# A ViT block on one core: both norms by broadcast rows of 1/std, centring folded into weights, new orders

### What does this kernel compute?

```python
h = patches @ W.T + b + pos                        # (64, 196, 256), 768 -> 256
n = layernorm(h)                                   # (x - mean) / sqrt(var + 1e-5), no affine part
attn = softmax(causal((n @ qk) @ n.T / 16))
h = h + attn @ n @ ov
n = layernorm(h)
prev = shift_by_one_token(n)                       # zero for the first token
r = sigmoid((mu_r * n + (1 - mu_r) * prev) @ W_r.T)
k = (mu_k * n + (1 - mu_k) * prev) @ W_k.T
out = h + r * (relu(k) ** 2 @ W_v.T)
```

### What was edited?

Centring: the columns of `qk` and `ov` are centred in the prologue (and `qk`'s rows, with 1/16 folded in), so that the first norm needs 1/std alone; 1/2 is folded into W_v. 1/std of a token (for the second norm also -mean/std) is stored to DRAM and loaded as a row on all 128 partitions; VectorE multiplies the channel layout by it. h2 itself is turned to channels, scaled and shifted in PSUM. The result is formed by channel and written so, the host reorders it. The PE transposes of `xn` (first norm) and of `gate` are gone; those of h, P and the second norm's tile (now `h2`) remain. A pair's r and k products come one step later (s-3), its last product at s-4; PSUM buffers, buffers in SBUF (`patH`, `hT` doubled) and the lists of all engines are new, `WARM` remains in the prologue only.

```diff
-WARM = {(0, "Z"): 28, (1, "X6"): 12, (2, "X6"): 16, (STEPS, "Y5"): 6, ... }
+FIRST, PEELED, UNROLL = -1, 5, 2
+LAST = STEPS + 3
+WARM = 28
...
 @block.sync
+            def spread_x(a):
+                    sp.wait_ge(s_rstd["X"], a.times(1, 1))
+                    sp.dma_start(lineX[k].rearrange("j (t p) -> p j t", p=TT), rstdX[:].unsqueeze(1),
+                                 allow_slow_non_contiguous=True).then_inc(s_line["X"][k], 16)
+                    sp.wait_ge(s_line["X"][k], a.times(8, 16 - 8 * k))
+                    sp.dma_start(rowX[:], lineX[k].to_broadcast([128, PAIR])).then_inc(s_row["X"][k], 16)
+            def step(s):
+                spread_x(s)
+                store(s + -4)
+                spread_y(s + -1)
...
 @block.gpsimd
+            def step(s):
+                for c in range(DC):
+                    xk_low(s + -3, c)
+                for c in range(DC):
+                    result(s + -4, c)
+                for c in range(DC):
+                    xr_low(s + -3, c)
+                if (s + 2).exists() and s.off + 2 != 0:
+                    patches_low(s + 2)
+                rstd_y(s + -1)
+                for c in range(DC):
+                    kk_low(s + -3, c)
+                rstd_x(s + 1)
...
 @block.scalar
-    normed (L326): xn of tokens 0, 1
+            def square(a, c):
+                    act.activation(kk[:, c, :], kk[:, c, :], ACT.Square).then_inc(s_kk, 1)
+            def previous(a, c, rest, o, s_mixed, s_done):
+                    act.activation(by_image(o[:, c, :]), shifted(c)[:, :, 0:T], ACT.Copy, scale=rest[:, c:c + 1]
+                                   ).then_inc(s_done, 1)
+            def load(a):
+                    act.dma_start(pix[a.side()][:], src).then_inc(s_pix[a.side()], 16)
...
 @block.vector
-    normed (L487): xn of tokens 2, 3; res (L539); kk (L576); dif (L598); exp_bias (L625)
+            def xn(a, c):
+                    dve.tensor_tensor(psA[:, c, 0:PAIR], hT[k][:, c, :], rowX[:], ALU.mult).then_inc(s_xn, 1)
+            def x2_scaled(a, c):
+                    dve.tensor_tensor(tokens, tokens, by_image(rowY[k][:, 0, :]), ALU.mult).then_inc(s_x2a, 1)
+            def x2_shifted(a, c):
+                    dve.tensor_tensor(tokens, tokens, by_image(rowY[k][:, 1, :]), ALU.add).then_inc(s_x2b, 1)
...
 @block.tensor
+            def step(s):
+                embeds(s + 1, 0, range(PC))
+                project_kv(s + -4, 0)
+                project_kv(s + -4, 1)
+                turn_exp(s + -1, 0)
+                project_k(s + -3, 0)
+                turn_h2(s + -2, 0)
+                turn_exp(s + -1, 1)
+                embeds(s + 1, 1, range(3))
+                turn_h2(s + -2, 1)
+                embeds(s + 1, 1, range(3, PC))
+                attention(s + -1, 0)
+                attention(s + -1, 1)
+                project_k(s + -3, 1)
+                project_q(s, 0)
+                by_token(s + 1, 0)
+                project_q(s, 1)
+                by_token(s + 1, 1)
+                values(s, 0)
+                values(s, 1)
+                project_r(s + -3, 0)
+                scores(s, 0)
+                scores(s, 1)
+                project_r(s + -3, 1)
```

More of the change, by code:

```diff
@@ L45 @@
 MASKED = -(2.0 ** 126)
[L46 to L60, removed]
+FIRST, PEELED, UNROLL = -1, 5, 2
+LOOPED = (STEPS - 3 - PEELED) // UNROLL * UNROLL
+LAST = STEPS + 3
+WARM = 28
 class At:
@@ L187, in block_kernel @@
         s_rstd = {v: sem(f"rstd_done{v}") for v in "XY"}
[L188 to L200, removed]
+        s_shift = sem("shift_done")
+        s_line = {v: [sem(f"line{v}_stored{k}") for k in range(2)] for v in "XY"}
+        s_row = {v: [sem(f"row{v}_loaded{k}") for k in range(2)] for v in "XY"}
+        s_xn, s_xnh, s_xnl = sem("xnT_done"), sem("xnT_high"), sem("xnT_low")
+        s_q, s_qh, s_ql = sem("q_pe"), sem("q_high"), sem("q_low")
+        s_v, s_vh, s_vl = sem("values_pe"), sem("values_high"), sem("values_low")
+        s_sc, s_max, s_exp, s_inv = sem("scores_pe"), sem("neg_max_done"), sem("exp_done"), sem("inverse_done")
+        s_x6, s_pth, s_ptl = sem("expT_pe"), sem("expT_high"), sem("expT_low")
+        s_av, s_h2 = sem("attention_pe"), sem("h2_done")
+        s_y2, s_h2T, s_x2a, s_x2b = sem("h2T_pe"), sem("h2T_copied"), sem("x2T_scaled"), sem("x2T_shifted")
+        s_pr, s_pk, s_xr, s_xk = sem("prev_r_done"), sem("prev_k_done"), sem("xr_done"), sem("xk_done")
         s_xrh, s_xkh, s_xrl, s_xkl = sem("xr_high"), sem("xk_high"), sem("xr_low"), sem("xk_low")
-        s_tanh, s_relu, s_kk, s_kkh, s_kkl = (
-            sem("tanh_done"), sem("relu_done"), sem("square_done"), sem("square_high"), sem("square_low"))
-        s_gated, s_sum = sem("gated"), sem("result")
+        s_r, s_tanh = sem("r_pe"), sem("tanh_done")
+        s_k, s_relu, s_kk, s_kkh, s_kkl = (
+            sem("k_pe"), sem("relu_done"), sem("square_done"), sem("square_high"), sem("square_low"))
+        s_kv, s_gated, s_sum = sem("kv_pe"), sem("gated"), sem("result")
         s_out = [sem(f"stored{k}") for k in range(2)]
@@ L211, in schedule, with pair_number @@
             prologue()
-            for s in range(PEELED):
-                step(At(s), s)
+            for s in range(FIRST, PEELED):
+                step(At(s))
             with eng.Fori(0, LOOPED, UNROLL) as base:
                 for j in range(UNROLL):
-                    step(At(PEELED + j, base), PEELED + j)
-            for s in range(PEELED + LOOPED, STEPS + LAST):
-                step(At(s), s)
+                    step(At(PEELED + j, base))
+            for s in range(PEELED + LOOPED, LAST + 1):
+                step(At(s))
+        def pair_number(a):
+            n = a.times(1)
+            if a.base is not None:
+                n = nc.s_assert_within(n, 0, STEPS - 1, skip_runtime_bounds_check_because=
+                                       "the loop's steps are at least 4 from either end")
+            return n
         @block.sync
@@ L229, in prologue @@
                 sp.dma_start(pix[1][:], x[1]).then_inc(s_pix[1], 16)
[L231 to L246, removed]
+            def spread_x(a):
+                if a.exists():
+                    k = a.side()
+                    sp.wait_ge(s_rstd["X"], a.times(1, 1))
[3 more added lines that the diff above has]
+                    sp.dma_start(rowX[:], lineX[k].to_broadcast([128, PAIR])).then_inc(s_row["X"][k], 16)
@@ L282, in low @@
[L282 to L305, removed]
+                pool.wait_ge(s_const, 4)
@@ new lines, in result @@
+            def result(a, c):
+                if a.exists():
+                    pool.wait_ge(s_gated, a.times(DC, c + 1))
+                    pool.tensor_tensor(gate[:, c, :], gate[:, c, :], h2T[a.side()][:, c, :], ALU.add
+                                       ).then_inc(s_sum, 1)
+            def step(s):
[11 more added lines that the diff above has]
+                rstd_x(s + 1)
@@ L326, in normed @@
-            def normed(v, a, src, dst):
-                act.wait_ge(s_shift[v], a.times(1, 1))
-                for t in (0, 1):
-                    act.activation(dst[:, t, :], src[:, t, :], ACT.Identity,
-                                   bias=shift[v][:, t:t + 1], scale=rstd[v][:, t:t + 1]).then_inc(s_norm[v], 1)
-            def highs(a, s_src, src, dst, s_done):
-                for c in range(DC):
-                    act.wait_ge(s_src, a.times(DC, c + 1))
-                    copy(dst[:, c, :], src[:, c, 0:PAIR]).then_inc(s_done, 1)
@@ L338, in weight_high, with patches_high, patches @@
-            def weight_high(n):
-                act.wait_ge(s_w[n], 16)
-                copy(mix_weights[n][1][:], mix_weights[n][0][:]).then_inc(s_wh, 1)
+            def patches_high(a, g):
+                two = slice(2 * g, 2 * g + 2)
+                return copy(patH[a.side()][:, two, :], pix[a.side()][:, two, :])
+            def patches(a, g):
+                if a.exists() and a.off != 0:
+                    if g == 0:
+                        act.wait_ge(s_pix[a.side()], a.times(8, 8 * a.side()))
+                        if due(a.times(DC, -DC)):
+                            act.wait_ge(s_embed, a.times(DC, -DC))
+                    patches_high(a, g).then_inc(s_zh, 1)
@@ new lines, in load, with embedded @@
+            def load(a):
+                if a.exists() and (a.base is not None or a.off >= 2):
+                    act.wait_ge(s_zl, a.times(2, -2))
+                    act.wait_ge(s_zl_pool, a.times(1, -1))
+                    src = x[bass.ds(pair_number(a), 1)].rearrange("n p c t -> p (n c) t")
+                    act.dma_start(pix[a.side()][:], src).then_inc(s_pix[a.side()], 16)
+            def embedded(a, m):
+                if a.exists():
+                    if due(a.times(DC, -DC)):
+                        act.wait_ge(s_xn, a.times(DC, -DC))
+                    act.wait_ge(s_embed, a.times(DC, m + 1))
```

(330 more changed lines are left out.)

690 lines of the change are left out of this document (269 added, 421 removed).

### What did one profiled run look like?

The page is one execution under the profiler, slowest core; times in us unless marked ns, Lnnn a source line. Parts: engine busy times, 40 slices in busy tenths (PEclk is TensorE's granted clock), DMA queues, the critical chain, the costliest instruction groups (busy, mean ns, idle before and its releaser), DMA issues.

```text
span 885.1 us, 17683 instructions
## 1 busy us (share of the span) xinstructions
PE 865.3 (98%) x6226; PEld 844.1 (95%) x6226; DVE 724.1 (82%) x1744; ACT 549.3 (62%) x1259; POOL 349.8 (40%) x355
## 2 busy tenths in 40 slices
PE   7799999999999999999999999999999999999997
PEld 6789999999999999999999999999999999999897
DVE  4488888888888888889888888888888888888875
ACT  5456656765666665666676665676566666566642
POOL 2133444444344444344444344444434444534331
PEclk9899999999999999999999999999999999999999
DMA  7100222210222211122211122211022221010001
GB/s 258 56 24 33 73 74 74 74 56 18 73 73 73 73 54 26 65 73 73 73 65 38 42 73 73 73 73 54 18 73 73 73 73 54 28 64 19 19 20 37
DMA packets 19642, 53.83 MB, mean 61 GB/s; under 512 B 1696, under 2 KB 14240, under 8 KB 15648
## 3 DMA queue, kind: packets, MB, share of 16 engines
q1 hardware_dynamic: 18464, 51.39, 16.8%
q10 hardware_dynamic: 1152, 2.10, 0.7%
HBM read 40.64 MB, written 12.85 MB: 60 GB/s over the span
## 4 chain that ended last, share of the span: by engine, by line
PE 92%; DVE 2%; ACT 2%; issue 1%; POOL 1%; DMA 0%; DVEq 0%; POOLq 0%; ACTq 0%
PE psZ L643 8%; PE psY L643 8%; PE psY L645 7%; PE psY L644 7%; PE psZ L644 7%; PE psZ L645 7%; PE psW L643 6%; PE psW L645 6%; PE psW L644 6%; PE psX L643 5%; PE psX L645 5%; PE psX L644 5%; PE psY L684 3%; PE psX L684 3%; PE psY L676 3%; PE psW L741 2%
## 5 line engine op out<-in xcount | busy, mean ns | idle before, releaser
L643 PE MATMUL psZ<-patH,WpH 128*128 128x392 f32 x384 | 135.5, 353 | 3.0 <-DVE patL L456 2.3
L644 PE MATMUL psZ<-patL,WpH 128*128 128x392 f32 x384 | 131.7, 343 | 0.0
L645 PE MATMUL psZ<-patH,WpL 128*128 128x392 f32 x384 | 131.3, 342 | 0.0
L271 POOL TENSOR_TENSOR patL<-pix,patH 128x784 fp32r<-128x784 f32 x32 | 67.4, 2107 | 157.3 <-ACT patH L313 157.3
L283 POOL TENSOR_TENSOR xrL<-xr,xrH 128x392 fp32r<-128x392 f32 x64 | 80.5, 1276 | 98.5 <-ACT xrH L313 98.5
L456 DVE TENSOR_TENSOR patL<-pix,patH 128x784 fp32r<-128x784 f32 x64 | 101.5, 1586 | 19.8 <-ACT patH L313 19.8
L330 ACT ACTIVATE xn<-h,shiftX,rstdX 98x256 f32<-98x256 f32 x64 | 35.0, 594 | 96.0 <-POOL shiftX L280 96.0
L283 POOL TENSOR_TENSOR kkL<-kk,kkH 128x392 fp32r<-128x392 f32 x60 | 60.6, 1031 | 57.1 <-ACT kkH L313 57.1
L643 PEld LDWEIGHTS psZ<-patH,WpH 128*128 128x128 f32 x384 | 72.8, 190 | 4.6 <-issue 3.3
L313 ACT ACTIVATE patH<-pix 128x784 fp32r<-128x784 f32 x96 | 75.5, 859 | 0.0
L643 PE MATMUL psW<-ovH,xnTH 128*98 128x256 f32 x256 | 73.8, 288 | 0.0
(11 more groups left out here) (133 smaller groups left out, 2873.9 us busy)
## 6 DMA issues: line engine op xcount, KB each, us to landing
pix<-in_x SPq DMA_DIRECT2D x31, 1176.0 KB, 5.1
out<-res SPq DMA_DIRECT2D x32, 392.0 KB
pix<-in_x SPq DMA_DIRECT2D x3, 392.0 KB, 5.8
raw_p<-in_L_tok_W ACTq DMA_DIRECT2D x3, 256.0 KB, 5.3
raw_qk<-in_L_attn_qk ACTq DMA_DIRECT2D x1, 256.0 KB, 6.1
raw_ov<-in_L_attn_ov ACTq DMA_DIRECT2D x1, 256.0 KB, 6.2
raw_Wr<-in_L_ffn_W_r ACTq DMA_DIRECT2D x1, 256.0 KB, 6.3
raw_Wk<-in_L_ffn_W_k ACTq DMA_DIRECT2D x1, 256.0 KB, 6.4
```

The source lines that it names most:

```text
L271: pool.tensor_tensor(patL[:, 2:4, :], pix[k % 2][:, 2:4, :], patH[:, 2:4, :].bitcast(F32), ALU.subtract).then_inc(s_zl_pool, 1)
L643: pe.matmul(o, lh, rh, start=first, stop=False)
L644: pe.matmul(o, lh, rl, start=False, stop=False)
L645: return pe.matmul(o, ll, rh, start=False, stop=last)
```

### How long did it take before?

| what | value |
|---|---|
| median of 3 runs | 887.45 us (886.19 to 887.47) |
| span of the profiled execution | 885.1 us |
| PE busy | 865.3 us (98%) |
| VectorE (DVE) busy | 724.1 us (82%) |
| ScalarE (ACT) busy | 549.3 us (62%) |
| GpSimd (POOL) busy | 349.8 us (40%) |
| chain that ended last | PE 92%, DVE 2%, ACT 2%, issue 1%, POOL 1% |
| DMA | 53.83 MB, 61 GB/s |

### What happened to the run time?

The kernel now needs 17.5% more time.

The changed kernel takes 1041.11 us (median of 4, 1040.42 to 1044.33) against 886.97 us before: a ratio of 1.175 (95% interval 1.173 to 1.177). It is 154 us slower, where 859 us was forecast.

The account below looks back on a forecast made before the run. The prediction took PE alone to bound the steady stretch: 887.5 us, less 48 for the removed turns, plus 15 for start and end and 5 for new waits, gave about 859 us, range 838 to 888 us.

Parts of the forecast that it names:

- PE alone sets the pace: Steady stretch: PE busy 345.5 of 346 us at full granted clock, while VectorE, ScalarE and GpSimd have 16%, 35%, 58% free.
- the change takes 1.5 us a step from its list: PE's list: turns of normed tile and gated result go, nothing is added; 48 us over 32 steps, a 24.8 us step.
- The other engines fit: VectorE's share falls; ScalarE swaps the norm for four scaled copies and two squares, GpSimd gets the residual; both keep slack.
- New waits of a few tenths of a microsecond a step: In each step, a few tenths of a microsecond of new waits, put at 5 us lost in all.
- Each norm goes through two transfers: Small transfer 4.9 us, so about 10 us, hidden in some 20 us between turn to tokens and next step's q product.
- The strongest way to the other side: PE waits over 2 us each step for a PSUM bank or late row: step 26.8 us or more, about 920 us; slower 0.14.
- 15 us given back by a deeper pipeline at start and end: Start and end: pipeline one step deeper, two transfers in a bare chain, no spare transposes holding the clock; 15 us lost.

### Why was the prediction wrong?

The main cause: the two stores that carry 1/std to DRAM. In the changed kernel each writes 4-byte elements that lie side by side in DRAM but come from neighbouring partitions, and it is reported as landed only after 6.65 us (second norm) and 9.5 us (first norm, behind a load of 392 KB). With the lines laid out in runs of 16 bytes (below: with the stores mended), and no list changed, the stores took 1.5 and 1.3 us and the kernel 823.27 us in place of 1041.11: those stores account for all of the loss and hid a gain of 63 us.

Point by point:

- PE alone sets the pace, the change takes 1.5 us a step from its list and adds nothing to it: right, and somewhat small. With the stores mended PE is busy for 344.87 of 346 us at full clock, and a step lasts 24.4 us (435.06 to 459.50 us, start to start of the turn to tokens) against 26.3: 1.9 us. The 0.4 us beyond the two removed turns lie mostly in turns that stayed: in one step of each kernel, by the distance of starts, the turn of P cost 0.39 us in place of 0.70, that of h 0.71 in place of 0.87.
- The other engines fit: right; with the wait for the first norm's row taken away alone (that norm's scaling left out) the kernel took 863.01 us, and with the stores mended PE waits 1.4 us in all for the normed tile. New waits of a few tenths of a microsecond a step, 5 us in all: too much; from 54 to 400 us, some 14 steps, PE was idle for 1.1 us against 0.5 before.
- Each norm goes through two transfers, a small one took 4.9 us, so about 10 us, hidden behind some 20: this is the step that failed, in three places. The 4.9 us was the row of a load, and it was used for a store of scattered elements that no row of before showed; load and store came to 13.9 us for the first norm. The room was not 20 us either: with the stores mended the norm's product starts 18.4 us after the turn to tokens (435.06 to 453.43 us), but half of that goes by before 1/std is ready, and from its store (444.25 us) to the product there are 9.2 us. And the two norms were reckoned apart, though one in-order list issues both: the first norm's store waits until the second's has landed, and three transfers in a row took 22.8 us of a 32.7 us step.
- What closes this chain into a ring was not seen: VectorE's list has the second norm's statistics behind the product with the first norm's row. So a late row delays the next store of the second norm, which delays the next row: 9.9 us from the product (541.73 us) to that store (551.60 us), and 22.8 us of transfers to the next product, make up the 32.7 us. Slack of a step cannot absorb a chain that feeds itself: it sets the step.
- The strongest way to the other side, a row that comes late, about 920 us: the right rival, but its size took only an added 2 us a step. PE idled 144.5 us more than with the stores mended, and its 5,604 instructions took 72.6 us more (869.9 against 797.3 us busy), since the waits for the normed tile were followed by matmuls 0.33 us apart at the lower clock. The sum, 217.1 us, is the whole difference of the spans.
- 15 us given back by a deeper pipeline at start and end: too much. In the prediction's own reckoning, the span without 32 steady steps, start and end take 821.8 - 32 x 24.44 = about 40 us with the stores mended, against some 43 before: nothing was given back. The bare ends did grow (the first turn of h to tokens comes at 17.7 us, 15.3 before, and from the last to the end it is 67.3 us, 56.6 before), but the first four steps took 16.7 to 21.9 us each in place of 24.1 to 26.7.
- So even with quick stores the forecast would have missed: 823.27 us lies below its range of 838 to 888. The 36 us from 859 are some 13 us more gained in the steps (0.4 us in each of 32), some 18 us at the ends (3 us won in place of 15 us lost) and the 5 us of waits.

The order of SyncE's list had a part, a lesser one: with both stores issued ahead of both loads, layout unchanged, the kernel took 999.17 us; then the second norm's row came late.

The page DMA: Bandwidth & Descriptors of the Trainium skill (section Anatomy of one DMA, written for transfers that GpSimd issues) says that a transfer's fixed cost is mostly the wait until the last write is confirmed, which "can cause a surprisingly long delay especially when the write target is HBM". This case shows the like for stores that SyncE issues: the packets of a 7.3 us store were moved within 1 us. How long that wait is hung on the layout here: stores of 1.5 KB took 1.4 us or 6.7 us, each alone on the queue. The same page of the Trainium skill (section Rules for kernel authors) advises to keep the last dimension contiguous, and gives as the reason that it otherwise comes down to one descriptor per element. The advice is borne out by the same two stores; but the number of elements was not what cost the time here: 98 of 4 bytes took 5.9 us alone, 392 of them 64 bytes apart 2.1 to 2.7 us.

### What carries over to other kernels?

Take a transfer's time from a row of its own kind, direction and element size; where the profile before has none, treat the chain as the largest open term rather than as the time of a load. When values of one per partition go through DRAM, lay the line out so that a partition's values are neighbours, and pay with a strided read. Follow each new hop around the in-order lists (queue included): if its result feeds the next step's same hop, its time is no longer hidden by slack.

### What did the runs show of the hardware?

- Alone on the queue, a store of 98 elements of 4 bytes into neighbouring DRAM addresses took 5.9 to 6.4 us, of 392 some 6.7 us, of 784 6.7 to 7.5 us; 392 elements 64 bytes apart 2.1 to 2.7 us, 512 bytes apart 1.7 to 1.8 us; 98 runs of 16 bytes, side by side, 1.4 us (once 2.4 us). Why neighbours cost so much, and at which distance it ends, stays open.
- The strided read of the row costs VectorE 0.87 us a pass of either norm in place of 0.57 us: DVE busy rose from 598.8 to 644.3 us while the kernel became 218 us faster.
- Behind a PE wait of 4.05 us the next matmuls started 0.33 us apart in place of 0.18, and in a stretch behind such a wait in another step the granted clock was 0.50. A third of what the late row cost (72.6 of 217.1 us) was this, not idleness.
